# First attention of an eight-core transformer kernel: the causal mask added in bands on three column tiles, one clearing product per bank, and the output product one step later

## The chip, the cores and the metric

The kernel runs on the eight cores of one Trainium2 chip, one launch, each core with its own program order over the same code. The metric is the device time in microseconds of the slowest core. A core has TensorE (PE, with its weight loads PEld), VectorE (DVE), ScalarE (ACT), GpSimd (POOL) and SyncE (SP, which issues nearly all transfers).

## The reference

Two transformer layers over x (32 batches, 100 rows, 256 columns). The change lies in the first layer's self-attention, whose core is

```python
h = _layernorm(x, axis=-1)
q, k, v = h @ Wq.T + bq, ctx @ Wk.T + bk, ctx @ Wv.T + bv      # 16 heads of 16 columns, ctx cut to 100 rows
logits = einsum('bhqd,bhkd->bhqk', q, k) / sqrt(16)
logits = where(tril(ones(100, 100)), logits, -inf)             # causal
logits = where(mask[:, None, None, :] != 0, logits, -inf)      # padded keys
context = einsum('bhqk,bhkd->bhqd', softmax(logits), v)
x = x + tanh(g_xattn[0]) * (context @ Wo.T + bo)
```

Behind it come a quantised feed-forward, a second attention and a second feed-forward, which the change leaves alone. Every core does all 32 batches of the first attention (the quantised feed-forward needs a maximum over all of them) and four batches of the second.

## The kernel before

`stage_attn0` is hand-scheduled: each engine has its instruction order written out, with semaphores between engines. Its main loop makes 34 steps t; step t finishes the softmax of batch t, starts the scores of batch t+1, weights the values of batch t-1, and normalises the rows of batch t-2. A batch has two halves h of eight heads.

What a batch passes through, by the names in the code:

- `scores(t, h)` on TensorE: two banks of `SC` (tile b_S), four heads of 100x100 each. `masked` first adds the mask to the bank by one 400-column product (`ones_ident` times `pad_rhs`, causal part and padded keys), with start=True, and then adds four 100-column products, one a head, of K=96 rows (bf16 parts of q and k stacked, `qs` and `ks`).
- `greatest(t, h)` on VectorE: the maximum of each row (reduce), and two short instructions that write its negative in two bf16 parts into `minus`. It signals `minus_ready`.
- `turn_minus(t, h)` on TensorE turns these, and `place_minus(t, h)` on ScalarE copies them into the rows of `qs` behind the stack (two instructions, tile b_qs).
- `shifted(t, r)`, r = 0 to 3, on TensorE: the scores again, turned, less the maximum, in one of three banks `ST`: one 400-column mask product and four 100-column products.
- `exps(t, r)` on ScalarE: `p`. `weighted_v(t, h)` on TensorE: 16 heads, each on one of four 32-column tiles, into `OP` (b_O). ScalarE copies that to `o_sb`.
- `turn_o(t)` on TensorE into bank `M_`; VectorE divides by the row sums (`on`); `turn_rows(on)` on TensorE; ScalarE copies the high part (`onT_high`), VectorE the low part (`onT_low`), `out_product(t)` on TensorE (six 256-column products into `M_`); VectorE makes `x1` (b_xb) and its variance; GpSimd the reciprocal root (`rstd`); ScalarE the normalised rows `xn`; `turn_rows(xn)` on TensorE; ScalarE copies them out (`xnT`, `turned_rows`); VectorE takes the row maximum (`absmax`).

All of `turn_o`, both `turn_rows` and `out_product` write the one bank `M_`, so they and their readers take turns: `turn_o` waits for the `x1` of the batch before, and `onT_low` waits for the `xnT` copy of the same step (`dve.wait_ge(xnT_ready, t - 1)`).

Between these lie the pieces, the projections for the batches that come later: per group of four batches K0, K1, V0, V1, X0, X1, Q0, Q1, all through one bank `PJ`, two a step (`between(t, 1, piece)` and `between(t, 3, piece)`) for t below 24. So steps repeat in fours: a K step (t % 4 = 0), a V step, an X step (transposes only), a Q step. With V1, ScalarE also normalises the next group's input rows (four instructions, tile b_rows); with Q1, VectorE also makes the low part of the next context (`c_below`, tile w_gate_low) and two statistics. From t = 24 the pieces are weight transposes and the second attention's keys and values.

The mask: SP loads row T of `pad_rhs` and `pad_lhs` for every batch, and GpSimd fills the other rows once. Order of TensorE in a step before: weighted_v, turn_minus(t,1), shifted(t,0), shifted(t,1), scores(t+1,0), piece, turn_o(t-1), shifted(t,2), shifted(t,3), turn_rows(xn), turn_rows(on), turn_minus(t+1,0), scores(t+1,1), piece, out_product(t-1).

## Time and profile before

| | us |
|---|---|
| median of 3 runs (632.44 to 633.21) | 633.09 |
| profiled execution | 633.0 |
| its span on the slowest core (core 7; the others' 624.0 to 630.9) | 631.2 |
| weighted_v of the first attention, first to last start | 63.3 to 328.6 |

The profiled execution's time is 1.8 us over its span and within 0.1 us of the median. The trace is that of core 7.

### The profile page before, as it was taken

The page shows a single profiled execution, that of the slowest core. Times are in us where ns is not written, and L with a number is a line of the kernel's source. Part 1 is how long each engine was busy: PE and PEld are TensorE (multiplying, and loading weights), DVE is VectorE, ACT ScalarE, POOL GpSimd, SP SyncE. Part 2 cuts the span into 40 slices and gives each one's busy share as a digit, 9 for nine tenths or more (in the row PEclk, how much of TensorE's full clock was granted, in tenths as well). Part 3 has the DMA queues.
Part 4 walks back from the last instruction along what each step waited for, and adds up shares of the span by engine and source line. Part 5 has one row for each costly group of instructions (what it writes and reads, how often), then busy time and mean ns, then how long its engine had stood idle before and what let it go on. Part 6 is the DMA issues. An engine that isn't in the chain of part 4 may idle for free. (4 is left out here: it accounts for less than half of the span.)

```text
span 631.2 us, 13528 instructions; the slowest of 8 cores (624.0 to 631.2 us)
## 1 busy us (share of the span) xinstructions
PE 499.2 (79%) x4915; PEld 427.2 (68%) x4915; DVE 459.9 (73%) x1045; ACT 412.0 (65%) x714; POOL 182.2 (29%) x231
## 2 busy tenths in 40 slices
PE   2759998989999999889996999998820018898884
PEld 2646887778888888767764999997720018476662
DVE  3626698998888887657664586399998975767962
ACT  3334877777878878776661475389995965366560
POOL 2311426668586766311211000300000002602000
PEclk9886999999999999999999899999985558768996
DMA  5799787877676757641624400000033026674000
GB/s 132 156 183 191 179 190 194 201 167 162 145 154 145 158 123 156 145 79 35 152 64 109 151 1 0 26 19 0 2 84 92 0 41 114 131 144 91 9 9 13
DMA packets 48109, 65.44 MB, mean 104 GB/s; under 512 B 15494, under 2 KB 44523, under 8 KB 46091
## 3 DMA queue, kind: packets, MB, share of 16 engines
q1 hardware_dynamic: 46555, 63.29, 45.3%
q10 hardware_dynamic: 1488, 1.29, 0.8%
q8 instruction: 40, 0.66, 0.5%
q14 instruction: 26, 0.21, 0.2%
HBM read 46.57 MB, written 17.95 MB: 102 GB/s over the span
## 5 line engine op out<-in xcount | busy, mean ns | idle before, releaser
L952 DVE TENSOR_REDUCE b_S<-b_S 100x8 f32<-100x800 f32 x64 | 63.7, 995 | 25.1 <-PE b_S L556 25.1
L764 ACT CAST b_qs<-b_ST 16x400 bf16<-16x400 f32 x128 | 56.0, 483 | 39.3 <-PE b_ST L583 38.5
L773 ACT ACTIVATE b_p<-b_ST 100x400 f32<-100x400 f32 x128 | 57.3, 500 | 5.3 <-PE b_ST L556 4.6
L73 PE MATMUL c_P<-up,late 128*128 128x400 f32 x288 | 54.8, 347 | 6.6 <-ACT up L1247 6.6
L73 PEld LDWEIGHTS c_P<-up,late 128*128 128x128 f32 x288 | 51.8, 188 | 9.4 <-ACT up L1247 9.3
L73 PE MATMUL c_P<-up,w_gate_high 128*128 128x400 f32 x192 | 51.8, 351 | 1.1 <-DVE up L1329 1.1
L1110 POOL TENSOR_TENSOR b_rstd<-b_ve,neg_half 100x1 f32<-100x1 f32 x32 | 17.8, 557 | 110.5 <-DVE b_ve L1013 110.5
L556 PEld LDWEIGHTS b_S<-b_ks,b_qs 96*100 96x100 bf16 x512 | 43.0, 128 | 6.2
L553 PE MATMUL b_S<-b_pad_rhs,ones_ident 101*100 101x400 bf16 x128 | 43.7, 341 | 4.0 <-issue 4.0
L556 PEld LDWEIGHTS b_ST<-b_qs,b_ks 112*100 112x100 bf16 x512 | 42.5, 127 | 6.0
L556 PE MATMUL b_S<-b_ks,b_qs 96*100 96x100 bf16 x512 | 45.4, 211 | 0.0
L556 PE MATMUL b_ST<-b_qs,b_ks 112*100 112x100 bf16 x512 | 44.9, 210 | 0.0
L553 PE MATMUL b_ST<-causal_rhs,b_pad_lhs 101*100 101x400 bf16 x128 | 43.3, 338 | 0.0
L86 PE MATMUL c_P<-ident,part 128*128 128x128 f32 x5 | 1.8, 393 | 52.4 <-DVE part L1422 32.8
L1903 DVE CUSTOM_DVE_ANT_0 h_biased<-h_S,late 100x361 f32<-100x361 f32 x64 | 32.4, 528 | 12.1 <-PE h_S L1615 11.9
L1995 POOL TENSOR_TENSOR h_rstd<-h_ve,neg_half 100x1 f32<-100x1 f32 x4 | 2.6, 646 | 127.3 <-DVE h_ve L117 127.3
L73 PEld LDWEIGHTS c_P<-up,w_gate_high 128*128 128x128 f32 x192 | 36.5, 193 | 1.7 <-DVE up L1329 1.7
L86 PEld LDWEIGHTS c_P<-ident,part 128*128 128x128 f32 x5 | 0.7, 171 | 53.5 <-DVE part L1422 33.2
L1247 ACT ACTIVATE gate<-c_P,scale 128x800 f32<-128x800 f32 x24 | 22.3, 929 | 22.1 <-PE c_P L73 22.1
L73 PE MATMUL c_P<-up,w_gate_low 128*128 128x400 f32 x96 | 33.6, 350 | 0.0
L1833 ACT ACTIVATE h_p<-h_p 121x600 f32<-121x600 f32 x24 | 16.9, 704 | 22.7 <-DVE h_p L1922 22.5
L605 PE MATMUL b_O<-b_p,b_va 100*17 100x100 f32 x1024 | 28.2, 250 | 0.0
(343 smaller groups left out, 1600.5 us busy)
## 6 DMA issues: line engine op xcount, KB each, us to landing
b_qs<-scratch_q SPq DMA_DIRECT2D x16, 400.0 KB, 7.9
scratch_k<-b_kp SPq DMA_DIRECT2D x8, 600.0 KB, 5.3
b_ks<-scratch_k SPq DMA_DIRECT2D x8, 600.0 KB, 7.4
scratch_q<-b_qp SPq DMA_DIRECT2D x7, 600.0 KB, 3.7
b_ks<-scratch_k SPq DMA_DIRECT2D x8, 400.0 KB, 8.6
b_qs<-scratch_q SPq DMA_DIRECT2D x16, 200.0 KB, 5.2
scratch_xn1T<-xnT SPq DMA_DIRECT2D x28, 100.0 KB
up<-scratch_xn1T SPq DMA_DIRECT2D x7, 400.0 KB, 6.5
```

The costliest lines, as they stand in the source:

```text
L73: last = nc.tensor.matmul(out, left[a](c), right[b](c), start=(n == 0), stop=(n == len(terms) - 1))
L553: nc.tensor.matmul(out[0:T, 0:4 * T], lhs, rhs[:, :, :].rearrange("p a n -> p (a n)"), start=True, stop=False, skip_group_check=True)
L556: last = nc.tensor.matmul(out[0:T, j * T:(j + 1) * T], left(heads + j), right(heads + j), start=False, stop=True, skip_group_check=True)
L605: last = nc.tensor.matmul(OP[r:r + DV, g * T:(g + 1) * T], va[t // G % VSLOTS][0:T, t % G, head, :], p[2 * h + j // QUARTER][:, j % QUARTE ...
L764: nc.scalar.copy(qs[t // G % 2][STACK:ROWS, HALF * h + 4 * b:HALF * h + 4 * b + 4, t % G * T:(t % G + 1) * T], ST[(4 * t + 2 * h) % len(ST ...
L773: nc.scalar.activation(p[r][:, :, :].rearrange("p j n -> p (j n)"), ST[n % len(ST)][0:T, 0:4 * T], ACT.Exp).then_inc(p_ready, 1)
L952: dve.tensor_reduce(top.rearrange("p (a j) -> p a j", a=2), SC[:, :, 0:4 * T].rearrange("p a (j n) -> p a j n", n=T), AX_X, ALU.max)\
L1110: pool.tensor_tensor(rstd[:, :], ve[:, :], keep["neg_half"][0:T, 0:1], ALU.pow).then_inc(pow1, 1)
L1247: nc.scalar.activation((gate, up)[phase][:, m:m + 2, cols(group(phase, t))], P_[:, j % BANKS:j % BANKS + 2, 0:GT], ACT.Abs if phase and t ...
L1833: nc.scalar.activation(p[i % NP][:, :, :], p[i % NP][:, :, :], ACT.Exp).then_inc(p_ready, 1)
L1903: dve.tensor_tensor_reduce(biased[j % 2][:, :], SC[j % 2][:, 0:S], bias[0:T, HALF * h + j, 0:S], 1.0, -3.0e38, ALU.add, ALU.max, top[h][:, ...
L1995: pool.tensor_tensor(rstd0[:, :], ve0[:, :], keep["neg_half"][0:T, 0:1], ALU.pow).then_inc(rstd0_ready, 1)
```

## The change

The 400-column mask products go. The causal mask is now added in two ways. Marks: 13 more rows behind the 96 of the stack (`PLAIN` = 109; `ROWS` = 125 with the maxima's rows) hold a row for padded keys, which SP loads from a scratch tensor with each group's `ks`, and pairs of rows for the edges in EDGES, which mask whole blocks and the last four places. Bands: what is left is added by three products a bank (`edges`), of 100 rows by 32 columns by 4x32 moving columns, on column tiles 0, 32 and 64. The first head's product of a bank has start=True, the others don't. The order of all engines changes with it: edges come behind further plain products, weighted_v behind shifted_edges(t,1), out_product(t-2) into the middle of step t, turn_rows(xn) to its end, and on the other engines what hangs on these.

```diff
+EDGES = (32, 64, 96, 97, 98, 99)
+MARKS = 2 * len(EDGES) + 1
...
+    PLAIN = STACK + MARKS
+    ROWS = PLAIN + 2 * HALF
...
-        p = ring("p", 4, [T, QUARTER, T])
+        p = ring("p", 6, [T, QUARTER, T])
...
-                def masked(out, lhs, rhs, heads, left, right):
-
-                    nc.tensor.matmul(out[0:T, 0:4 * T], lhs, rhs[:, :, :].rearrange("p a n -> p (a n)"),
-                                     start=True, stop=False, skip_group_check=True)
+                def plain(out, heads, left, right):
                     for j in range(4):
-                        last = nc.tensor.matmul(out[0:T, j * T:(j + 1) * T], left(heads + j), right(heads + j),
-                                                start=False, stop=True, skip_group_check=True)
+                        nc.tensor.matmul(out[0:T, j * T:(j + 1) * T], left(heads + j), right(heads + j),
+                                         start=j == 0, stop=False, skip_group_check=True)
+
+                def edges(out):
+
+                    for r in range(0, 96, 32):
+                        edge = slice(T - 32 - r, T - r)
+                        last = nc.tensor.matmul(out[r:r + 32, 0:4 * T].rearrange("p (a n) -> p a n", a=4)[:, :, edge],
+                                                keep["ones_ident"][0:T, r:r + 32],
+                                                keep["causal_rows"][:, edge].rearrange("p (a n) -> p a n", a=1)
+                                                .to_broadcast([T, 4, 32]),
+                                                start=False, stop=True, tile_position=(0, r), skip_group_check=True)
                     return last
...
-                    wait_from_one(pe, top_ready, 2 * t + h)
...
+                    wait_from_one(pe, minus_ready, 2 * t + h)
...
+                    if main:
+                        turn_minus(t, 1)
+                        shifted_plain(t, 0)
+                        shifted_plain(t, 1)
+                    if ahead:
+                        scores_plain(t + 1, 0)
+                    if main:
+                        shifted_edges(t, 0)
+                        shifted_edges(t, 1)
                     if tail:
                         weighted_v(t - 1, 0)
                         weighted_v(t - 1, 1)
+                    if ahead:
+                        scores_edges()
+                    if behind and t <= B:
+                        out_product(t - 2)
...
                     if main:
-                        shifted(t, 2)
-                        shifted(t, 3)
+                        shifted_plain(t, 2)
+                        shifted_plain(t, 3)
+                    if ahead:
+                        turn_minus(t + 1, 0)
+                        scores_plain(t + 1, 1)
+                    if main:
+                        shifted_edges(t, 2)
+                        shifted_edges(t, 3)
+                    if ahead:
+                        scores_edges()
...
+                for u in range(2):
+                    sp.dma_start(ks[u][PLAIN:ROWS, :, :].bitcast(U16), ap["select_bits"]).then_inc(select_here, 16)
                 sp.wait_ge(mask_neg, 1)
-                load_pads(0)
+                sp.dma_start(dram["pads"].rearrange("g (b n) -> (g b) n", b=G), pads[:, :]).then_inc(pads_stored, 16)
```

In the prologue SP issues five more loads (the marks of `ks` and `qs` for both buffers, 12 and 13 rows of 16x400 bf16, and `turned_marks`), and no `load_pads`; the eight fills by GpSimd are gone.

TensorE over one X step of the loop, before (from weighted_v to the second half's shifted; a row with x is a run of equal instructions):

```order
L605 MATMUL b_O<-b_p,b_va 17x100 x16
L583 MATMUL b_ST<-ones_ident,b_minus 112x100
L553 MATMUL b_ST<-causal_rhs,b_pad_lhs 100x400
L556 MATMUL b_ST<-b_qs,b_ks 100x100 x4
L553 MATMUL b_S<-b_pad_rhs,ones_ident 100x400
L556 MATMUL b_S<-b_ks,b_qs 100x100 x4
...
L86 MATMUL b_M<-ident,b_o_sb 100x128 x4
```

The same engine in the changed kernel, from the end of an X step to the first half of the Q step behind it:

```order
L88 MATMUL b_M<-ident,b_xn 128x100 x2
L599 MATMUL b_ST<-ones_ident,b_minus 125x100
L555 MATMUL b_ST<-b_qs,b_ks 100x100 x8
L555 MATMUL b_S<-b_ks,b_qs 100x100 x8
L562 MATMUL b_ST<-causal_rows,ones_ident 32x4x32 x6
L624 MATMUL b_O<-b_p,b_va 17x100 x16
L562 MATMUL b_S<-causal_rows,ones_ident 32x4x32 x6
L75 MATMUL b_M<-wo_high,b_onT_high 100x256
...
L88 MATMUL b_M<-ident,b_o_sb 100x128 x4
```

The scores b_S are complete only behind weighted_v, and the output product now stands between them and turn_o (b_M<-b_o_sb) of the same step.

ScalarE at the end of a V step, before (b_p is exps, b_qs place_minus, b_rows the next group's input):

```order
L773 ACTIVATE b_p<-b_ST 100x400 [waits b_pv_mm,b_st_mm] x2
L833 CAST b_onT_high<-b_M 128x200 [waits b_onT_mm]
L780 COPY xnT<-b_M 128x200 [waits b_xnT_mm]
L764 CAST b_qs<-b_ST 16x4x100 [waits b_m_mm]
L764 CAST b_qs<-b_ST 16x4x100
L721 ACTIVATE b_rows<-b_x,b_off,b_rstd 100x256 [waits b_piece_mm,b_rstd0]
L721 ACTIVATE b_rows<-b_x,b_off,b_rstd 100x256 x3
```

and in the changed kernel:

```order
L804 ACTIVATE b_p<-b_ST 100x400 [waits b_pv_mm,b_st_mm] x2
L867 CAST b_onT_high<-b_M 128x200 [waits b_onT_mm]
L817 ACTIVATE b_xn<-b_xb,b_off,b_rstd 100x256 [waits b_xnT_mm,b_rstd]
L795 CAST b_qs<-b_ST 29x4x100 [waits b_m_mm]
L795 CAST b_qs<-b_ST 29x4x100
L752 ACTIVATE b_rows<-b_x,b_off,b_rstd 100x256 [waits b_piece_mm,b_rstd0]
L752 ACTIVATE b_rows<-b_x,b_off,b_rstd 100x256 x3
L811 COPY xnT<-b_M 128x200 [waits b_xnT_mm]
```

The normalised rows b_xn moved in front of b_qs, and the xnT copy behind the piece's work.

VectorE from the end of a Q step into the K step, before:

```order
L1036 TENSOR_REDUCE absmax<-b_xn 100x1 [waits b_xn]
L1044 TENSOR_TENSOR b_onT_low<-b_M,b_onT_high 128x200 [waits b_xnT,b_onT]
L952 TENSOR_REDUCE b_S<-b_S 100x8 [waits b_minus,b_s_mm]
...
L874 SCALAR_TENSOR_TENSOR b_qrest<-b_PJ,bq_sb,b_qp 128x400 [waits b_lo,b_hi]
L851 TENSOR_TENSOR w_gate_low<-c_first,w_gate_high 128x800 [waits b_c_high]
L885 BN_STATS b_st<-x_first 100x6 [waits b_x_loaded0]
L885 BN_STATS b_st<-x_first 100x6
L1005 SCALAR_TENSOR_TENSOR b_xb<-b_M,gates,b_xb 100x256 [waits b_xb,b_y_mm]
...
L952 TENSOR_REDUCE b_S<-b_S 100x8 [waits b_minus,b_s_mm]
```

and in the changed kernel:

```order
L990 TENSOR_REDUCE b_S<-b_S 100x8 [waits b_minus,b_s_mm]
...
L1078 TENSOR_TENSOR b_onT_low<-b_M,b_onT_high 128x200 [waits b_xnT,b_onT]
L1082 TENSOR_REDUCE absmax<-b_xn 100x1 [waits b_xn]
L912 SCALAR_TENSOR_TENSOR b_qrest<-b_PJ,bq_sb,b_qp 128x400 [waits b_lo,b_hi]
L889 TENSOR_TENSOR w_gate_low<-c_first,w_gate_high 128x800 [waits b_c_high]
L923 BN_STATS b_st<-x_first 100x6 [waits b_x_loaded0]
L923 BN_STATS b_st<-x_first 100x6
L990 TENSOR_REDUCE b_S<-b_S 100x8 [waits b_minus,b_s_mm]
...
L1044 SCALAR_TENSOR_TENSOR b_xb<-b_M,gates,b_xb 100x256 [waits b_xb,b_y_mm]
```

The reduce b_S of the next batch now stands in front of x1 (b_xb), and onT_low, with its wait for xnT, behind the step's second reduce.

## Rows read from the trace of the kernel before

**Rows 1.** Windows, X, Q, K, V step: length; busy PE, PEld, DVE, ACT, POOL; clock; DMA.

```profile
205.99:213.32 7.33, 6.76 (x98) 5.57 (x97) 5.45 (x14) 6.58 (x16) 5.52 (x7) 1.00 0.90 154
213.32:221.32 8.00, 7.89 (x101) 7.03 (x100) 7.01 (x20) 6.01 (x15) 6.87 (x9) 1.00 0.58 159
221.32:229.93 8.61, 7.94 (x102) 7.05 (x101) 8.07 (x24) 6.81 (x15) 4.11 (x8) 1.00 0.71 139
229.93:238.55 8.62, 8.53 (x113) 7.71 (x112) 6.82 (x17) 7.08 (x16) 5.99 (x7) 1.00 0.36 109
```

**Rows 2.** Timeline, TensorE, X step: start, us, engine, line, instruction, run length.

```profile
205.19 0.28 PE L73 MATMUL b_M<-wo_high,b_onT_high 128*100 128x256 f32 x1
...
205.99 0.88 PE L605 MATMUL b_O<-b_p,b_va 100*17 100x100 f32 x32
206.80 0.25 PE L583 MATMUL b_ST<-ones_ident,b_minus 100*112 100x100 bf16 x1
...
207.06 0.35 PE L556 MATMUL b_ST<-b_qs,b_ks 112*100 112x100 bf16 x4
207.24 0.34 PE L553 MATMUL b_ST<-causal_rhs,b_pad_lhs 101*100 101x400 bf16 x1
...
208.32 0.52 PE L86 MATMUL b_PJ<-ident,b_rows 100*128 100x100 f32 x4
209.32 0.64 PE L86 MATMUL b_M<-ident,b_o_sb 128*100 128x128 f32 x4 [0.48 <-ACT b_o_sb L818]
209.80 0.33 PE L553 MATMUL b_ST<-causal_rhs,b_pad_lhs 101*100 101x400 bf16 x1
```

**Rows 3.** Timeline, VectorE, X step, then from a Q step into a K step.

```profile
208.52 1.00 DVE L952 TENSOR_REDUCE b_S<-b_S 100x8 f32<-100x800 f32 x1 [1.07 <-PE b_S L556]
...
221.35 0.63 DVE L874 SCALAR_TENSOR_TENSOR b_qrest<-b_PJ,bq_sb,b_qp 128x400 f32<-128x400 f32 x1
221.90 0.98 DVE L851 TENSOR_TENSOR w_gate_low<-b_c,w_gate_high 128x800 fp32r<-128x800 f32 x1
222.80 0.75 DVE L885 BATCH_NORM_STATS2 b_st<-b_x 100x6 f32<-100x256 f32 x2
223.46 0.47 DVE L1005 SCALAR_TENSOR_TENSOR b_xb<-b_M,gates,b_xb 100x256 f32<-100x256 f32 x1
...
224.72 1.00 DVE L952 TENSOR_REDUCE b_S<-b_S 100x8 f32<-100x800 f32 x1
...
226.04 0.25 DVE L1023 RECIPROCAL b_rsum<-b_M 100x16 f32<-100x16 f32 x1
...
226.66 0.62 DVE L874 SCALAR_TENSOR_TENSOR b_krest<-b_PJ,bk_sb,b_kp 128x400 f32<-128x400 f32 x1
...
227.69 0.41 DVE L1036 TENSOR_REDUCE absmax<-b_xn 100x1 f32<-100x256 f32 x1
228.06 0.37 DVE L1044 TENSOR_TENSOR b_onT_low<-b_M,b_onT_high 128x200 fp32r<-128x200 f32 x1
```

**Rows 4.** Timeline, ScalarE, from a V step into an X step, then a Q step.

```profile
204.65 2.08 ACT L721 ACTIVATE b_rows<-b_x,b_off,b_rstd 100x256 f32<-100x256 f32 x4
207.09 0.87 ACT L764 CAST b_qs<-b_ST 16x400 bf16<-16x400 f32 x2 [0.36 <-PE b_ST L583]
207.99 0.90 ACT L773 ACTIVATE b_p<-b_ST 100x400 f32<-100x400 f32 x2
208.77 0.50 ACT L818 COPY b_o_sb<-b_O 128x400 f32<-128x400 f32 x1
...
217.00 0.59 ACT L709 ACTIVATE b_qp<-b_PJ,bq_sb 128x400 bf16<-128x400 f32 x1 [0.40 <-PE b_PJ L73]
217.49 0.59 ACT L825 ACTIVATE b_xn<-b_xb,b_off,b_rstd 100x256 f32<-100x256 f32 x1
...
218.81 0.33 ACT L833 CAST b_onT_high<-b_M 128x200 fp32r<-128x200 f32 x1
```

**Rows 5.** Window of the prologue, columns as in the first group.

```profile
30.00:45.00 15.00, 10.02 (x57) 8.90 (x56) 5.43 (x13) 5.70 (x11) 3.17 (x4) 0.87 0.97 166
```

**Rows 6.** Timeline, TensorE, the first scores of the prologue.

```profile
46.93 0.34 PE L553 MATMUL b_S<-b_pad_rhs,ones_ident 101*100 101x400 bf16 x1 [4.00 <-issue]
```

**Rows 7.** Window of step 29, where the pieces are the second attention's.

```profile
298.12:308.67 10.55, 9.61 (x106) 7.66 (x105) 6.73 (x18) 6.14 (x14) 3.06 (x4) 1.00 0.55 134
```

More of the change, by code:

```diff
@@ L216, in stage_attn0 @@
             "c_loaded", "k_stored", "q_stored", "ks_loaded", "qs_loaded")]
-        pad_loaded, stored = [[sem(f"{n}{u}") for u in range(SLOTS)] for n in ("pad_loaded", "stored")]
+        stored = [sem(f"stored{u}") for u in range(SLOTS)]
+        pads_stored = sem("pads_stored")
         (piece_mm, hi_ready, rest_ready, mid_ready, lo_ready, v_ready, turned, stats0, aggr0, var_eps0, rstd0_ready, xn0_ready,
@@ L585, in turn_minus, with shifted_plain @@
                         .then_inc(m_mm, 1)
-                def shifted(t, r):
+                def shifted_plain(t, r):
                     n = 4 * t + r
@@ L655, in _ @@
                         weighted_v(t - 1, 1)
+                    if ahead:
+                        scores_edges()
+                    if behind and t <= B:
+                        out_product(t - 2)
                     if t == B:
                         piece(NPIECES - 2)
-                    if main:
-                        turn_minus(t, 1)
-                        shifted(t, 0)
-                        shifted(t, 1)
-                    if ahead:
-                        scores(t + 1, 0)
                     between(t, 0, piece)
@@ L678, in _ @@
                         pe.wait_ge(on_ready, t)
-                    if behind and t != B:
+                    if t > B:
                         turn_rows(xn, xn_ready, t - 2, C * T, xnT_mm)
@@ L682, in _ @@
                         turn_rows(on, on_ready, t - 1, 0, onT_mm)
-                    if ahead:
-                        turn_minus(t + 1, 0)
-                        scores(t + 1, 1)
                     between(t, 3, piece)
+                    if behind and t < B:
+                        turn_rows(xn, xn_ready, t - 2, C * T, xnT_mm)
                     if t == B:
                         stream_ones(nc, SC[:, 0, 0:4 * T], keep["ones_ident"], 6)
-                    if tail:
                         out_product(t - 1)
@@ L821, in _ @@
                         turned_rows(t - 3)
[L822 to L826 removed]
+                    if t >= B:
+                        normalise_rows(t)
                     if main:
@@ L834, in _ @@
                             .then_inc(onT_ready, 1)
-                    if behind and t != B:
+                    if behind and t < B:
+                        normalise_rows(t)
+                    if t > B:
                         turned_rows(t - 2)
@@ L839, in _ @@
                     between(t, 3, piece)
+                    if behind and t < B:
+                        turned_rows(t - 2)
                     if t == 0:
@@ L1000, in _ @@
                     main, ahead, tail, behind = t < B, t < B - 1, 0 < t <= B, t > 1
+                    if ahead:
+                        greatest(t + 1, 0)
                     if behind:
@@ L1033, in _ @@
                         between(t, 1, next_rows)
-                    if behind:
-                        dve.wait_ge(xn_ready, t - 1)
-                        dve.tensor_reduce(keep["absmax"][0:T, t - 2:t - 1], xn[:, :], AX_X, ALU.max,
-                                          apply_absolute_value=True).then_inc(absmax, 1)
                     if t == B:
@@ L1040, in _ @@
                     between(t, 2, whole)
+                    if ahead:
+                        greatest(t + 1, 1)
                     if tail:
@@ L1045, in _ @@
                                           ALU.subtract).then_inc(onT_low, 1)
-                    if ahead:
-                        greatest(t + 1, 1)
+                    if behind:
+                        dve.wait_ge(xn_ready, t - 1)
+                        dve.tensor_reduce(keep["absmax"][0:T, t - 2:t - 1], xn[:, :], AX_X, ALU.max,
+                                          apply_absolute_value=True).then_inc(absmax, 1)
                     between(t, 3, whole)
@@ L1127, in _ @@
                         between(t, 2 * half, piece)
+                        if half == 0 and t > 1:
+                            pool.wait_ge(var_eps, t - 1)
+                            wait_from_one(pool, xn_ready, t - 2)
+                            pool.tensor_tensor(rstd[:, :], ve[:, :], keep["neg_half"][0:T, 0:1], ALU.pow).then_inc(pow1, 1)
+                            pool.wait_ge(pow1, t - 1)
+                            pool.tensor_scalar(off[:, :], mv[:, 0:1], rstd[:, 0:1], -1.0, ALU.mult, ALU.mult)\
+                                .then_inc(rstd_ready, 1)
                         between(t, 2 * half + 1, piece)
@@ L2119, in host_arrays @@
     chosen = np.arange(2 * HALF)[:, None, None] % HALF == np.arange(H)[None, :, None] % HALF
+    place = np.arange(T)
+    bits = lambda rows: (np.ascontiguousarray(rows, np.float32).view(np.uint32) >> 16).astype(np.uint16)
+    is_query = np.stack([place >= 0] + [place >= T - e for e in EDGES] + [place >= e for e in EDGES])
+    is_key = np.stack([place >= e for e in EDGES] + [place >= T - e for e in EDGES])
+    a["query_marks"] = np.tile(bits(is_query), (1, G))
+    a["key_marks"] = np.tile(bits(np.where(is_key, NEG, 0.0)), (1, G))
+    a["turned_marks"] = rows(bits(is_query).T)
     a["select_bits"] = np.where(np.broadcast_to(chosen, (2 * HALF, H, GT)), 0x3F80, 0).astype(np.uint16)
```

112 lines of the change are left out of this document (48 added, 64 removed).

## The prediction

> **What bounds the kernel now.** I read the windows first, step by step, then the timelines of TensorE, VectorE and ScalarE over the same steps. The loop repeats in groups of four steps; an X, Q, K and V step take 7.33, 8.00, 8.61 and 8.62 us, 32.56 together, and TensorE is busy in 31.12 of them, VectorE in 27.35, ScalarE in 26.48 [rows 1]. The reader is to see that TensorE is the bound, at a granted clock of 1.00, but with little under it: VectorE has 5.2 us of room in four steps and ScalarE 6.1, and both are in-order engines whose work hangs on TensorE's and on each other's. Where TensorE does wait, it is just for these: 0.48 us in the X step for the o_sb copy, because ScalarE comes late out of the four b_rows instructions of the V step [rows 2, 4]. So the question for the change is what the order of the waits allows, not what TensorE saves.
>
> **What TensorE saves.** Four 100-column products, 400 columns, take 0.18 us (207.06 to 207.24) [rows 2], and turn_minus with one mask product 0.26 (206.80 to 207.06), so a mask product costs 0.18 and a turn_minus 0.08. Eight mask products a step go: 1.44 us. K grows from 96 and 112 to 109 and 125 rows: no more columns, so I count nothing for it. In their place come 24 edge products a step of 128 columns. The trace has none of these. Bounds for a bank of three: side by side, 128 columns, 0.06 us; one after the other, 384 columns, 0.17. The nearest row is weighted_v, also on 32-column tiles: 32 in 0.81 us, 0.025 each [rows 2]. I take three times that, 0.075 a bank, 0.60 a step (bounds 0.46 to 1.38). Going over to column tiles costs something too: from the first product of out_product to weighted_v are 0.80 us, its 6x256 columns are worth 0.69, so 0.11 is the way in, and I take 0.10 for the way out, inside weighted_v's 0.81. A second such stretch a step adds 0.2. Net 1.44 - 0.60 - 0.20 = 0.64 us a step, 2.6 in four: a stream of 28.5.
>
> **What the new order makes of it.** I lay one step out from two points: b, where TensorE begins shifted_plain(t,0), and c, where it begins turn_o.
>
> From b to c: four plain banks 0.72, way in 0.11, two banks of edges 0.15, weighted_v 0.71 without its way out, two banks of edges 0.15: the scores are ready at b+1.84. VectorE starts its reduce 0.20 behind TensorE's last product (208.32 to 208.52), and the reduce now stands in front of x1: reduce with its two short instructions 1.32 (224.72 to 226.04), x1 0.47 [rows 3], handing on to TensorE 0.05 (o_sb ends at 209.27, turn_o starts at 209.32) [rows 2, 4]. turn_o needs x1, because both use M_: c = b+3.88. TensorE itself is there at b+1.84+0.10+0.69 and the piece: 3.15 in an X step (piece 0.52), 3.71 in K and Q (6x400 columns, 1.08), 4.01 in V (12x256 columns, 1.38). So c is b+3.88, in V b+4.01.
>
> From c to the next b: turn_o 0.48 (209.32 to 209.80), two plain banks 0.36, turn_minus 0.08, two plain banks 0.36, way in 0.11, the first bank of edges 0.075: 1.47. ScalarE follows 0.20 later and runs, in its order, two exps 0.78 (207.99 to 208.77), onT_high 0.23, xn 0.49 (0.33 and 0.59 long [rows 4], a tenth of which overlaps, as 217.00 to 217.49 shows for a 0.59), and place_minus 0.87; its result frees shifted_plain(t+1,0) at c+4.09. Before, xn stood in front of the exps and TensorE had the rest of the step between the exps and the next shifted.
>
> A step so takes 7.97 us, a V step 8.10, four 32.0: with nothing late, 0.55 less than now.
>
> Two things are late. **V into X.** Behind place_minus (c+4.04) ScalarE has b_rows, 2.08, and only then the xnT copy, 0.33 (as long as onT_high, the same shape): c+6.45. onT_low waits for it, and behind onT_low on VectorE stand absmax, the piece's evacuation and the next reduce: 6.50, +0.28 (onT_low 0.37 with a tenth overlapped), +0.37, +0.55 (221.35 to 221.90, a Q piece, for V's): free at c+7.70. The scores are there at the next b+2.04, which is c+6.13: 1.57 late, and x1, turn_o and the rest with them. **Q into K.** xnT is done at 4.04+0.49+0.33 = 4.86, VectorE goes on at 4.91, 5.19, 5.56, 6.11, and then has c_below 0.90 and two statistics 0.66 [rows 3]: c+7.67, 1.54 late. After K and X it is free at 6.11, in time. Before, VectorE had x1 first and xnT right behind onT_high, and did all this in TensorE's shadow.
>
> Four steps: 3 x 7.97 + 8.10 + 1.57 + 1.54 = 35.1 against 32.56, so +2.55; the steps 2 to 23 are 5.5 groups: **+14.0 us**.
>
> The steps 28 to 31 have long pieces and TensorE is busy in 9.61 of 10.55 [rows 7]; there the 0.64 counts, four times: -2.6 (bounds 0 and -5). In 24 to 27 I count nothing. **Prologue:** SP loads 25 rows of 12.8 KB twice, 0.64 MB, which at 166 GB/s is 3.9 us on queues that are 0.97 busy [rows 5], ahead of the keys and queries for which TensorE waits 4.00 us [rows 6]. Between 0 and 3.9 I take 1.5; the fills by GpSimd and the small pad loads that go are off that path. The p ring of six and the padded keys by one load a group I count at nothing: the ring only keeps exps(t,0) from waiting for weighted_v, which now comes later, and SP issues fewer loads than before.
>
> Sum: the profiled execution's 633.0 (its span 631.2 and 1.8 around it; median 633.09) + 14.0 - 2.6 + 1.5 = **646**.
>
> Of the engines that empty PSUM, VectorE is the busier, 27.35 us in four steps, and ScalarE has 26.48 [rows 1]. The Trainium skill, TensorEngine Tiling (Array Packing), Performance Considerations, PSUM Bottleneck, says that tiling makes TensorE faster but not the emptying of PSUM, which may become the bottleneck. Read as a bound by busy time, its rule would not bind here, 27.35 being under TensorE's new 28.5, and the sum by it would be the first rival's below, 610; by the waits it is 646.
>
> **The rivals.** *The stream sets the step (faster).* If every wait falls in TensorE's shadow, four steps take 28.5: -4.06 x 5.5 = -22.3, with -2.6 and +1.5: 610. For it speaks the room of VectorE and ScalarE; against it the path b to c to b, 7.97 without any piece in it. *Nothing late (faster).* If xnT, behind the piece on ScalarE, does not hold VectorE up, four steps take 32.0: -3.0 - 2.6 + 1.5: 629. The mechanism has one place, the wait of onT_low, and one price, 3.1 us in four steps; it decides at 0.75 us: below that the kernel is faster, above slower. For it: before, b_rows' lateness costs TensorE no more than 0.48 [rows 2]. Against: the xnT copy did not stand behind b_rows then. *One of the two late alone (slower):* 637. *Edges one after the other (slower).* Then a bank costs 0.17, and b to the next b has five of them in its path: 0.48 a step in 30 steps, +14: 660. *It does nothing:* the savings and the waits cancel, between 632 and 634.
>
> **How the numbers follow.** My sum 0.48 (its own range 638 to 654); one late alone 0.06; edges one after the other 0.12; cancels 0.06; nothing late 0.20; the stream 0.08. The time is that of the likeliest, 646. The range leaves out the stream, and the upper part of the serial edges: 624 to 657. Faster by over 0.2% (which is about what a measurement of this kernel can tell from no change) 0.28, within 0.2% 0.06, slower 0.66.
>
> **What the changed profile would show.** Six edges of two banks in 0.15 us, not 0.35. turn_o waiting for VectorE's b_xb in K, X and Q steps, about 1.3 us more in X and K. shifted's first product waiting for ScalarE's b_qs in all. onT_low waiting for ScalarE's xnT, about 1 us after a Q step's second reduce and 3 us in a V step. Groups of four near 35 us, TensorE's share of the loop near 0.8. The loop's start up to 4 us later. I am wrong if VectorE's reduce in K and X steps follows TensorE's last edge within 0.3 us: then nothing is late. A granted clock below 1.00 in the loop would make it worse than the sum.

## The result and the profile after

The changed kernel takes 686.83 us (median of 5 runs, 682.98 to 706.67) against 633.09 of the kernel before (632.44 to 634.59 beside it): **1.0825 times as long, 95% interval 1.0775 to 1.0876**. The forecast was 646, 624 to 657: the direction was right, the size was not. The ratios here and below leave out runs that one die's lower clock made clearly longer, as the highest here; milder ones stay in, most of all among the runs of the kernel before with medians of 640.37 and 640.59, and make the ratios to these about half a per cent low. The profiled execution took 686.83; its slowest core is core 6 with a span of 685.0 (before: core 7, 631.2).

The page of the changed kernel: its span, TensorE's granted clock in 40 slices in tenths, and three groups (busy us, mean ns, then idle time in front of them and what ended most of it):

```profile
span 685.0 us, 14459 instructions; the slowest of 8 cores (672.6 to 685.0 us)
...
PEclk9968897797987989987799999999997555968996
...
L555 PE MATMUL b_S<-b_ks,b_qs 109*100 109x100 bf16 x512 | 40.7, 231 | 12.5 <-issue 12.4
L1078 DVE TENSOR_TENSOR b_onT_low<-b_M,b_onT_high 128x200 fp32r<-128x200 f32 x32 | 11.7, 367 | 55.4 <-ACT xnT L811 55.0
...
L88 PE MATMUL b_M<-ident,b_o_sb 128*100 128x128 f32 x128 | 22.1, 301 | 19.0 <-DVE b_xb L1044 16.1
```

Two of the waits that were forecast are there (onT_low for xnT, turn_o for x1). The first line was not forecast: the scores wait 12.4 us for nothing that a semaphore of an engine explains ("issue"). And the clock in the loop's slices is 7 to 9 tenths.

The windows of an X, Q, K and V step, columns as in [rows 1], which they answer:

```profile
195.67:209.18 13.51, 9.28 (x117) 7.72 (x119) 7.38 (x19) 8.18 (x20) 6.93 (x8) 0.66 0.68 129
209.18:219.29 10.11, 9.77 (x120) 8.59 (x123) 5.80 (x16) 5.45 (x13) 4.86 (x6) 0.77 0.28 75
219.29:229.11 9.82, 8.12 (x121) 6.61 (x123) 8.15 (x25) 6.80 (x16) 4.63 (x8) 1.00 0.79 138
229.11:237.47 8.36, 7.98 (x133) 7.39 (x135) 6.12 (x16) 6.23 (x15) 7.04 (x8) 1.00 0.46 137
```

41.80 us for four, against 32.56 in [rows 1] and 35.1 forecast. The V step, at a clock of 1.00, is 0.26 shorter than before and has TensorE busy 0.55 less. X and Q carry the loss, and there the mean granted clock is 0.66 and 0.77. Over the span: the steps 3 to 23 last 222.5 us (79.00 to 301.53), before 174.7 (79.18 to 253.89), +47.8; the steps 24 to 27 +8.4, 28 to 31 -0.1; everything else, -2.3.

That X step on TensorE (the same view as [rows 2]; piece work left out):

```profile
195.76 0.86 PE L624 MATMUL b_O<-b_p,b_va 100*17 100x100 f32 x31
196.44 0.28 PE L562 MATMUL b_S<-causal_rows,ones_ident 100*32 100x128 bf16 x6
197.97 0.36 PE L75 MATMUL b_M<-wo_high,b_onT_high 128*100 128x256 f32 x1 [1.25 <-DVE b_onT_low L1078]
...
200.71 1.06 PE L88 MATMUL b_M<-ident,b_o_sb 128*100 128x128 f32 x4 [1.25 <-DVE b_xb L1044]
201.56 0.90 PE L555 MATMUL b_ST<-b_qs,b_ks 125*100 125x100 bf16 x8
...
206.24 0.90 PE L555 MATMUL b_ST<-b_qs,b_ks 125*100 125x100 bf16 x8 [0.31 <-ACT b_qs L795]
208.31 0.90 PE L555 MATMUL b_S<-b_ks,b_qs 109*100 109x100 bf16 x8 [1.17 <-issue]
```

Three waits of over 1 us in one step. Up to 198.90 the granted clock is 1.00, from there to 209.18 its mean is 0.56, most of it at the lower of the two levels (1.2 GHz; the full one is 2.4): turn_o's four products take 0.85 (200.71 to 201.56) where [rows 2] has 0.48.

What VectorE, ScalarE and SP do there, one fence each:

```profile
197.55 0.37 DVE L1078 TENSOR_TENSOR b_onT_low<-b_M,b_onT_high 128x200 fp32r<-128x200 f32 x1 [3.77 <-ACT xnT L811]
...
198.76 0.99 DVE L990 TENSOR_REDUCE b_S<-b_S 100x8 f32<-100x800 f32 x1
...
200.07 0.48 DVE L1044 SCALAR_TENSOR_TENSOR b_xb<-b_M,gates,b_xb 100x256 f32<-100x256 f32 x1
```

```profile
195.18 1.57 ACT L752 ACTIVATE b_rows<-b_x,b_off,b_rstd 100x256 f32<-100x256 f32 x3
196.77 0.33 ACT L811 COPY xnT<-b_M 128x200 f32<-128x200 f32 x1
```

```profile
197.12 0.38 SPq L410 DMA_DIRECT2D scratch_xn1T<-xnT  x1
197.60 1.86 SPq L100 DMA_DIRECT2D b_qs<-scratch_q  x4
```

The first two are the forecast's "V into X", as laid out: xnT behind b_rows, onT_low, absmax and the piece behind it, the reduce 2.2 us after its scores (2.0 more than the usual 0.2; forecast 1.57). The third shows the step that the forecast missed. SP issues the store of the turned rows at 197.12, the moment xnT is done, and only then the four loads of the next group's queries. The last of them lands at 208.21; the scores that need it start at 208.31, after a wait of 1.17 us. On this core it happens four times between 160 and 300, with waits of 1.02, 1.17, 2.40 and 2.67 us, each ended 0.1 us behind the last load's landing.

### The profile page after: what moved, and what is told of

The parts are those of the page before. It is cut to its first block and busy times, and to the rows that moved or that the text cites. A ratio compares the mean times of both kernels' runs of the same rounds, so it can differ in the third digit from the quotient of the medians.

```text
span 685.0 us, 14459 instructions; the slowest of 8 cores (672.6 to 685.0 us)
## 1 busy us (share of the span) xinstructions
PE 517.5 (76%) x5427; PEld 443.4 (65%) x5427; DVE 459.8 (67%) x1044; ACT 412.9 (60%) x714; POOL 177.6 (26%) x223
## 5 line engine op out<-in xcount | busy, mean ns | idle before, releaser
L795 ACT CAST b_qs<-b_ST 29x400 bf16<-29x400 f32 x128 | 56.0, 483 | 10.7 <-PE b_ST L599 9.2
L555 PE MATMUL b_S<-b_ks,b_qs 109*100 109x100 bf16 x512 | 40.7, 231 | 12.5 <-issue 12.4
L1078 DVE TENSOR_TENSOR b_onT_low<-b_M,b_onT_high 128x200 fp32r<-128x200 f32 x32 | 11.7, 367 | 55.4 <-ACT xnT L811 55.0
L555 PE MATMUL b_ST<-b_qs,b_ks 125*100 125x100 bf16 x512 | 38.9, 225 | 8.6 <-ACT b_qs L795 7.9
L555 PEld LDWEIGHTS b_S<-b_ks,b_qs 109*100 109x100 bf16 x512 | 35.2, 148 | 13.4 <-issue 13.4
L555 PEld LDWEIGHTS b_ST<-b_qs,b_ks 125*100 125x100 bf16 x512 | 35.3, 141 | 11.9 <-issue 11.7
L624 PE MATMUL b_O<-b_p,b_va 100*17 100x100 f32 x1024 | 36.8, 284 | 0.0
L88 PE MATMUL b_M<-ident,b_o_sb 128*100 128x128 f32 x128 | 22.1, 301 | 19.0 <-DVE b_xb L1044 16.1
L88 PEld LDWEIGHTS b_M<-ident,b_o_sb 128*100 128x100 f32 x128 | 15.5, 141 | 24.9 <-issue 20.1
```

The costliest lines, as they stand in the source:

```text
L88: return nc.tensor.matmul(out, in_, ident, start=True, stop=True, is_transpose=True)
L555: nc.tensor.matmul(out[0:T, j * T:(j + 1) * T], left(heads + j), right(heads + j), start=j == 0, stop=False, skip_group_check=True)
L624: last = nc.tensor.matmul(OP[r:r + DV, g * T:(g + 1) * T], va[t // G % VSLOTS][0:T, t % G, head, :], p[(4 * t + 2 * h + j // QUARTER) % le ...
L795: nc.scalar.copy(qs[t // G % 2][STACK:ROWS, HALF * h + 4 * b:HALF * h + 4 * b + 4, t % G * T:(t % G + 1) * T], ST[(4 * t + 2 * h) % len(ST ...
L1078: dve.tensor_tensor(onT[1][:, :, :], M_[:, 0:C * T].rearrange("p (c n) -> p c n", c=C), onT[0][:, :, :], ALU.subtract).then_inc(onT_low, 1)
```

## The experiments

My theory after the result: two late inputs, the xnT copy behind b_rows and the query loads behind the store, make TensorE wait, and the waits make its clock fall, which costs as much again. Rivals: the edges on column tiles are slow; the order as such can't be met; the clock alone is the loss. The ratios are to runs of the kernel before made beside each on the same chip (their medians differ, 633.0 to 640.6, so neither times nor ratios tell differences under 1%; there the traces of the steps are read). The last two columns are ranges over the eight cores of the profiled execution; "lower level" is the time in the steps 3 to 23 at a granted clock of one half.

| kernel | us | ratio, 95% interval | steps 3 to 23, us | lower level, us |
|---|---|---|---|---|
| before | 633.09 | 1 | 174.6 to 174.9 | 0 |
| changed | 686.83 | 1.0825 (1.0775 to 1.0876) | 214 to 223 | 37 to 65 |
| filler products | 685.42 | 1.0786 (1.0726 to 1.0846) | 212 to 221 | 24 to 44 |
| whole mask, new order | 688.33 | 1.0823 (1.0790 to 1.0856) | 215 to 219 | 24 to 31 |
| output product in its old place | 647.12 | 1.0161 (1.0117 to 1.0205) | 179 to 188 | 0 to 10 |
| bands alone, old order | 643.99 | 1.0111 (1.0075 to 1.0147) | 176 to 182 | 3 to 10 |
| store last | 675.20 | 1.0601 (1.0510 to 1.0692) | 201 to 203 | 17 to 27 |
| rows first | 672.28 | 1.0553 (1.0482 to 1.0625) | 197 to 204 | 20 to 34 |
| both | 662.13 | 1.0371 (1.0277 to 1.0465) | 187 to 191 | 6 to 14 |
| both, whole mask | 663.09 | 1.0472 (1.0438 to 1.0505) | 191 to 197 | 0 to 7 |
| whole mask, old order | 634.96 | 0.9976 (0.9932 to 1.0019) | 173.5 to 174.4 | 0 |
| bands twice, old order | 645.35 | 1.0184 (1.0149 to 1.0218) | 181 to 185 | 0 to 7 |
| bands where TensorE is full | 634.46 | 1.0013 (0.9990 to 1.0035) | 173.4 to 174.9 | 0 to 3 |
| the same, late steps only | 635.29 | 0.9947 (0.9908 to 0.9987) | 173.2 to 174.1 | 0 |

**Filler products in TensorE's waits.** Products of 400 columns into a bank that is free at that point, four to six ahead of the waits for x1, onT_low and the query loads:

```diff
+def fill(t, n):
+    for _ in range(n):
+        nc.tensor.matmul(ST[(4 * t + 2) % len(ST)][0:96, 0:4 * T], keep["ones_ident"][:, 0:96], row, ...)
+if 10 < t < W_FIRST // 2 - PIECES and t % G == 3:
+    fill(t, 5)    # ahead of scores_plain(t + 1, 0)
```

> The changed kernel with TensorE kept busy in its longest waits: products of 400 columns into a free bank, four ahead of out_product and six ahead of turn_o in X steps, five ahead of turn_o in K steps, five ahead of the scores in Q steps. They compute nothing that is used and stay within the waits. Theory A (the waits cost 28 us over the steps 3 to 23, the stream saves about 12, and the other 32 us of the loss are TensorE at its lower clock level, which the waits bring on): the loop's granted clock goes back above 0.95 and the time to 645 to 660. Theory B (the clock is a bystander, the waits alone make the loss): it stays within 5 us of 687.

The time at the lower level went down by a third (mean of the cores 53.5 to 34.8 us), and the kernel's time stayed, as the second expectation had it. The fillers stand in TensorE's own order and delay what is behind them where an input is not late, and twice as much where they run at 1.2 GHz; that this is what took the gain away is my reading, not tested. Inconclusive on the clock.

**One whole mask product in the new order.** The three edges of a bank become one product of 400 columns:

```diff
-for r in range(0, 96, 32):
-    last = nc.tensor.matmul(out[r:r + 32, ...][:, :, edge], ..., tile_position=(0, r), ...)
+return nc.tensor.matmul(out[0:T, 0:4 * T], keep["ones_ident"][0:T, :], <causal_rows, four heads>, ...)
```

> The changed kernel, the three edge products of a bank replaced by one 400-column product of the whole causal mask in the same place: no column tiles but weighted_v's. Theory A (the order makes the waits): 5 to 20 us slower than the change, as five of these banks lie in each step's path and each gets 0.1 us longer, less a second way into column tiles. Theory T (the products on column tiles, and going over to them, are what costs): well under 687, 660 or less.

The same time, with no column tiles in the scores at all. So the edges are not what makes the new order slow. They are not without effect in it: the time at the lower level is 27.3 us (mean of the cores) with the whole mask and 53.5 with the edges, which takes away what their shorter stream saves.

**The output product in its old place**, with xn, xnT, x1 and the reduces where they were; bands, and weighted_v behind the shifted edges, stay:

```diff
-if behind and t <= B:
-    out_product(t - 2)
 ...
+if tail:
+    out_product(t - 1)
```

> The changed kernel with out_product, the normalised rows and what hangs on them back in the order of before on all engines (out_product(t-1) at the step's end, xnT right behind onT_high, x1 ahead of the reduce); bands, marks and weighted_v behind the shifted edges stay. Theory A: the waits on onT_low and b_xb are gone, the clock holds, TensorE's stream is 0.4 to 0.6 us a step shorter than before: 615 to 632. Theory T: still above 650.

647.12: of the 54 us that were lost, about 40 go with "one step later". Below 632, as expected, it is not.

**The bands alone**, everything else in the order of before (edges behind the plain products of the same half):

```diff
 if main:
     turn_minus(t, 1); shifted_plain(t, 0); shifted_plain(t, 1)
 if ahead:
     scores_plain(t + 1, 0)
 if main:
     shifted_edges(t, 0); shifted_edges(t, 1)
```

> Only the bands and marks: order of all engines as before, the edges right behind the plain products of the same half. Theory A: no new wait, three more ways into column tiles a step, so 0.2 to 0.4 us a step less: 622 to 632. Theory T: 650 or more.

643.99, 8 us more than the kernel before beside it (636.04), where 622 to 632 had been expected: the bands cost something in the order of before too. On this kernel's core 0, where a step begins:

```profile
187.01 0.88 PE L624 MATMUL b_O<-b_p,b_va 100*17 100x100 f32 x32
189.38 0.23 PE L599 MATMUL b_ST<-ones_ident,b_minus 100*125 100x100 bf16 x1 [1.49 <-issue]
189.50 0.54 PE L555 MATMUL b_ST<-b_qs,b_ks 125*100 125x100 bf16 x8
189.88 0.54 PE L555 MATMUL b_S<-b_ks,b_qs 109*100 109x100 bf16 x8
190.35 0.29 PE L562 MATMUL b_ST<-causal_rows,ones_ident 100*32 100x128 bf16 x6
190.48 0.28 PE L562 MATMUL b_S<-causal_rows,ones_ident 100*32 100x128 bf16 x6
```

and two of its windows, columns as in [rows 1]:

```profile
190.70:194.10 3.40, 3.40 (x18) 3.23 (x16) 1.50 (x4) 2.22 (x5) 3.23 (x4) 0.50 0.07 22
194.10:197.82 3.72, 3.64 (x43) 3.08 (x41) 3.56 (x10) 2.87 (x8) 1.51 (x2) 1.00 0.26 55
```

The edges of two banks start 0.13 us apart; eight plain products take 0.38 (189.50 to 189.88), and the first edge comes 0.47 after the second eight began, so the way in is about 0.1. But TensorE stands 1.49 us in front of turn_minus with nothing to wait for that another engine gives, and 1.3 us later its clock is at the lower level: this Q step takes 10.81 us where [rows 1] has 8.00. Such waits are looked at below, with the bands twice.

**Store last.** SP's store(t-2) goes behind the step's own parts, so that the query loads no longer stand behind xnT:

```diff
-if t > 1:
-    store(t - 2)
 between(t, 2, piece)
 between(t, 3, piece)
+if t > 1:
+    store(t - 2)
```

> The changed kernel with one edit in SP's queue: store(t-2) is issued behind the step's parts instead of ahead of them, so that the q loads no longer stand behind a wait for xnT. Theory of the blocked queue: the waits of the scores of each fourth step (12.4 us in all on the slowest core) go, and with the half-level clock that follows them some 10 to 20 us: 668 to 677 us. Rival, the waits of the order: scores were only the last of several late inputs in that step, the next one (the minus rows, xnT) is behind them, and the time stays within 2 us of the changed kernel, 683 to 689.

675.20: 11 to 14 us less, as the blocked queue's theory had it. No core has a wait of the scores over 0.25 us left. In the same place of the loop SP issues the loads ahead of the store, 12.6 us before the scores that need them, which follow without a wait (the second fence; there would be a bracket at its end):

```profile
184.51 1.71 SPq L100 DMA_DIRECT2D b_qs<-scratch_q  x4
188.85 0.38 SPq L410 DMA_DIRECT2D scratch_xn1T<-xnT  x1
```

```profile
197.12 0.61 PE L555 MATMUL b_S<-b_ks,b_qs 109*100 109x100 bf16 x8
```

Its four steps (X, Q, K, V) show what the late rows cost when the loads are in time; X is at a clock of 0.99:

```profile
225.24:235.09 9.85, 6.33 (x117) 5.25 (x119) 6.28 (x17) 7.42 (x19) 4.58 (x7) 0.99 0.85 198
235.09:244.63 9.54, 9.20 (x121) 8.00 (x123) 6.79 (x19) 6.06 (x15) 7.14 (x9) 0.83 0.20 44
244.63:254.35 9.72, 8.10 (x121) 6.61 (x123) 8.04 (x25) 6.80 (x16) 5.90 (x9) 1.00 0.71 110
254.35:262.70 8.35, 7.97 (x133) 7.38 (x135) 6.12 (x16) 6.24 (x15) 6.09 (x7) 1.00 0.44 118
```

**Rows first.** ScalarE writes xnT ahead of the quarter's piece work:

```diff
-between(t, 3, piece)
 if behind and t < B:
     turned_rows(t - 2)
+between(t, 3, piece)
```

> The changed kernel with one edit on ScalarE: the turned rows of x (xnT) of batch t-2 are written ahead of the quarter's piece work (b_rows, xn0) instead of behind it. Theory of the late row write (VectorE's onT_low stood idle for 55 us in all behind xnT): the V, X and Q steps shorten, 41.8 us of four steps become about 38 to 39, TensorE's clock falls less often, and the time comes to 655 to 670 us. Rival, the blocked queue (SP's store of batch t-2 holds back the q loads): the Q steps keep their 1.0 to 2.7 us wait for scores, the time stays above 672. Rival, the order as such (b to c to b of 7.97 is not reached with anything moved): above 680, as the changed kernel.

672.28, 14.6 us less, at the bound between the two expectations: both mechanisms are at work, and the wait of the scores stays, 0.4 to 1.9 us on its slowest core. The copy now stands ahead of b_rows (first fence, ScalarE), and the same place in the loop has onT_low waiting 1.32 in place of 3.77 (second fence, VectorE):

```profile
221.93 0.33 ACT L811 COPY xnT<-b_M 128x200 f32<-128x200 f32 x1
222.15 2.08 ACT L752 ACTIVATE b_rows<-b_x,b_off,b_rstd 100x256 f32<-100x256 f32 x4
```

```profile
222.36 0.37 DVE L1078 TENSOR_TENSOR b_onT_low<-b_M,b_onT_high 128x200 fp32r<-128x200 f32 x1 [1.32 <-ACT xnT L811]
```

**Both edits.**

> Both edits: the row write first on ScalarE and the store last on SP. If the two late inputs make the loss, the steps come to about 36 us for four, the half-level stretches nearly go, and the time is 640 to 660 us. If they are only two of several, each covered by the next, the time is 660 to 680. If the order itself is what TensorE's clock can't stand, it stays above 680.

662.13: the two late inputs make about half of the loss, and are two of several (the second expectation). Four steps (X, Q, K, V) in which its clock does not fall:

```profile
185.80:194.56 8.76, 6.11 (x116) 5.26 (x118) 6.60 (x18) 7.32 (x18) 4.62 (x5) 1.00 1.01 220
194.56:202.80 8.24, 7.85 (x120) 6.55 (x122) 6.74 (x19) 5.97 (x15) 6.44 (x9) 1.00 0.42 93
202.80:212.05 9.25, 7.87 (x121) 6.57 (x123) 8.06 (x25) 6.83 (x16) 6.22 (x9) 1.00 0.76 143
212.05:220.41 8.36, 7.96 (x132) 7.38 (x134) 6.25 (x17) 6.25 (x15) 7.04 (x8) 1.00 0.44 109
```

34.61 us. With TensorE's program in the same order as in the changed kernel, its busy time in four steps falls from 35.14 us to 29.79 and its clock is 1.00: of the 7.19 us between 41.80 and 34.61, 5.35 is the same work at the lower level, and 1.84 is time waited. That most of the lower clock comes of the two late inputs is shown so: neither edit touches TensorE's program, and over the steps 3 to 23 the time at the lower level falls from 53.5 us (mean of the cores) to 11.2. What stays is 2.05 us more than before in four steps, and a clock that still falls now and then. Over the whole kernel the cores' mean span is still 27.0 us above before: 15.1 in the steps 3 to 23, 5.8 in 24 to 27, 1.7 in 28 to 31, 3.8 ahead of step 3.

**Both edits and the whole mask.**

> The changed kernel with the row write first, the store last, and one whole mask product of 400 columns a bank in the place of the three bands. Both late inputs alone left 660 us, 187 to 191 us for the steps 3 to 23 and 6 to 14 us of them at the half level. Theory of the stream (the shorter stream adds to the idle time that makes the clock fall): the half-level stretches go, the undisturbed four steps of about 34.6 us stay or grow by 0.3, and the time is 645 to 655 us. Rival, the idle stretches of the order alone make the clock fall (27 us of TensorE's gaps in these steps against 10): the clock falls as often, and the time is 658 to 668.

The clock went as the theory of the stream had it (no stretch at the lower level in the steps 3 to 23 on five cores), the time as its rival. The sum of four undisturbed windows, and a window in which the clock is low:

```profile
sum 35.69, PE 31.77 PEld 26.65 DVE 27.29 ACT 26.34 POOL 22.89; mean PE 7.94 PEld 6.66 DVE 6.82 ACT 6.59 POOL 5.72
```

```profile
285.25:297.27 12.02, 9.56 (x102) 7.77 (x101) 5.22 (x14) 6.75 (x16) 1.50 (x3) 0.78 0.76 164
```

The four steps take 1.08 more than with bands, and TensorE is busy 1.98 more (31.77 to 29.79), the order being the same; that the mask product is back in the path from b to b is the likely reason. So in the repaired new order the bands save about a quarter of a microsecond a step where the clock holds, and part of it is lost by the clock: over the steps 3 to 23 the cores' mean is 189.8 us with bands and 192.5 without, 2.7 less where 21 such steps would give 5.7, with 11.2 and 1.7 us at the lower level. In the steps 24 to 27 four of the eight cores still have such stretches; the step 25 above took 8.53 at 1.00 before.

**The whole mask in the old order**: the kernel of the bands alone with one mask product a bank. It keeps the rows of marks and the padded keys.

> The order of the kernel before, with the pad and the diagonal marks in the stack, and the causal mask as one whole product of 400 columns behind the plain products, in the place of the three bands: TensorE's stream is as long as before. Theory of the stream (the bands' shorter stream leaves TensorE more idle, and the granted clock falls for 3 to 10 us in the steps 3 to 23): no stretch below 1.00 in these steps, and 634 to 638 us, the kernel before. Theory of the column tiles or of the marks: low stretches of 3 to 10 us stay, and 641 to 648 us, as the bands alone.

As the theory of the stream had it: no stretch at the lower level on any core, and the time of the kernel before. The sum of four steps (X, Q, K, V), 32.56 in [rows 1]:

```profile
sum 32.35, PE 30.79 PEld 26.61 DVE 27.35 ACT 26.34 POOL 22.50; mean PE 7.70 PEld 6.65 DVE 6.84 ACT 6.59 POOL 5.62
```

Marks, the loads of the padded keys and the larger ring cost nothing that can be measured. In the traces this kernel is even a little shorter than before: 174.0 against 174.7 us in the steps 3 to 23 and 38.8 against 39.3 in 28 to 31 (means of the cores). What the bands cost in the old order, then, comes with their 24 products in the place of 8.

**The bands twice, in the old order**: the loop over the column tiles runs through twice, so the mask's entries are -2e30.

```diff
-for r in range(0, 96, 32):
+for r in (0, 32, 64, 0, 32, 64):
```

> The order of the kernel before with the bands issued twice over (the mask's entries are then -2e30 in place of -1e30, which the exponential takes to the same zero): by the rows of the bands alone (six bands 0.13 us) TensorE's stream grows by 0.52 us a step, back to about that of the kernel before, all of it on column tiles. Theory of the stream (what counts is how long TensorE stands idle): the half-level stretches of the bands alone (3 to 10 us) go, and the time is 634 to 640 us. Rival, the column tiles (products on 32 columns of the array are what lets the clock fall): the stretches stay or grow, and the time is 643 to 652.

Between the two: the stretches at the lower level got fewer (none on three cores), so column tiles don't make them by themselves; yet the time was 645, not 634 to 640. On core 4, with a clock of 1.00 throughout the loop, the steps 3 to 23 still took 182.4. There:

```profile
197.77 0.36 PE L624 MATMUL b_O<-b_p,b_va 100*17 100x100 f32 x7
199.57 0.76 PE L624 MATMUL b_O<-b_p,b_va 100*17 100x100 f32 x25 [1.44 <-issue]
```

weighted_v stops for 1.44 us after 7 of its 32 products, where no instruction has a wait in the program. The queue that brings TensorE's code points to the reason; its row in the bands twice, the bands alone and the whole mask, in this order:

```profile
q8 instruction: 50, 0.82, 0.6%
```

```profile
q8 instruction: 44, 0.72, 0.5%
```

```profile
q8 instruction: 40, 0.66, 0.5%
```

The columns are packets, MB and share: the code comes in pieces of 16 KB, 40 of them before and with the whole mask, 44 with bands, 50 with bands twice. A piece landed at 198.2, 1.4 us before weighted_v went on, and one at 188.0, 1.4 before the 189.38 above; nine such waits on these two cores each ended 1.3 to 1.6 us behind a landing. Waits of this kind (over 0.25 us, ended 1.2 to 1.7 us behind a landing, in the steps 1 to 31) add up to 0.6 to 4.4 us a core with the bands alone, 3.8 to 5.9 with the bands twice, and 0 in the kernel before and with the whole mask. The Trainium skill, Runtime: NRT & Kernel Launch, Instruction fetch mechanics, says that code is fetched in blocks of 16 KiB while the one before is executed, and that passing from one to the next is mostly hidden. The size agrees (0.72 MB in 44 packets); that it is hidden holds here for the kernel before and not for those with bands in the old order. That the fetch is the cause is inferred from times and counts; no run took the fetches away. It is not all that the bands twice cost: TensorE is busy 168.1 us in the steps 3 to 23 (mean of the cores) against 163.7 before, where the same had been expected.

**Bands only where TensorE is busy throughout** (old order; the whole mask elsewhere), and then the same without the steps 1, 5 and 9:

```diff
+def masks(t, out):
+    return edges(out) if t % G == 1 or t >= 28 else whole_mask(out)
```

> The order of the kernel before with the whole mask product, and the bands only in the steps in which TensorE is busy throughout (each fourth step, with the V pieces, and the steps from 28 on). The V steps had 8.53 of 8.62 us busy and took 8.42 to 8.55 with the bands; the steps 29 and 30 fell from 10.54 and 10.12 to 10.34 and 9.92. If the gain is had only there and no clock falls: 7 times 0.1 and 0.4 to 0.6 on the last steps, 1 to 2 us below the whole mask in the old order, 0.2 to 0.4% faster than the kernel before. Rival, the bands let the clock fall wherever they stand: 638 us or more.

> As the bands where TensorE is busy throughout, without the steps 1, 5 and 9: the whole mask product there, in the old order. In the kernel with bands in all of these steps, four of eight cores had one stretch of 3.4 us at the half level, in step 9, and needed 174.9 us for the steps 3 to 23 in place of 173.4. If these stretches came of the bands in step 9, no core shows one, the steps 3 to 23 take 173.4 to 174.0 on all cores (174.6 to 174.9 in the kernel before), the last steps keep their 0.4 us, and the ratio is 0.995 to 0.999. Rival, the stretches come wherever the bands stand next to a wait: one appears in another step, and the ratio is 1.000 to 1.004.

The first is the kernel before: 1.2 us gained in the loop on four cores, and one stretch of 3.4 us at the lower level, in step 9, on the other four. The second shows none on any core. Its ratio of 0.9947 is below what had been expected, and more than the traces bear out: its lowest run is 633.05 and that of the kernel before beside it 633.33. A V step and the step 29 of it, to be read beside [rows 1, 7]:

```profile
230.70:239.12 8.42, 8.20 (x129) 7.33 (x128) 6.85 (x17) 7.03 (x16) 6.03 (x7) 1.00 0.38 112
298.38:308.72 10.34, 9.40 (x122) 7.34 (x121) 6.78 (x18) 6.14 (x14) 3.06 (x4) 1.00 0.59 135
```

and a V step of the whole mask in the old order:

```profile
230.74:239.26 8.52, 8.43 (x113) 7.54 (x112) 6.78 (x17) 6.96 (x16) 6.03 (x7) 1.00 0.38 109
```

Beside the kernel before each of the first two is 0.2 us shorter, and the steps 3 to 23 by 0.6 to 1.6 on the cores, some 1.7 us or 0.3% with the last steps. But the whole mask alone has most of that: its V step is 0.1 shorter already, its step 29 takes 10.35 (median of the cores, before 10.54, here 10.33), and its steps 28 to 31 take 38.8 (before 39.3, here 38.9). To the bands themselves falls 0.1 us in each V step, and nothing in the last steps.

## Why the prediction was wrong, point by point

- **Edges, right; TensorE's saving, a little too high.** Two banks in 0.13 us (forecast 0.15), way in 0.10 (0.11). With both edits, bands against the whole mask, TensorE is busy 1.98 us less in four steps, 0.50 a step (forecast 0.64). Against the kernel before it is only 1.33 less (31.12 to 29.79; forecast 2.6), most of it in X and V, as the new order with the whole mask is busier than before (31.77). The rival of edges one after the other is out.
- **The path b to c to b, right within 0.3 us.** In a K step of the kernel with both edits the scores are done 1.8 behind b (forecast 1.84) and c to the next b is 4.3 (4.09); the V step took 8.36 (8.10).
- **V into X, right.** Forecast 1.57 late, 9.54 in all; with the loads in time, the X step took 9.85 at a clock of 0.99. **Q into K, right:** forecast 9.51, measured 9.72 there.
- **"SP issues fewer loads than before", costed at nothing: wrong, and the first step that failed.** I counted SP's loads, not its order. xnT moved to the end of the step, store waits for xnT, and behind it in SP's order stand the query loads: 11 to 14 us with the lower clock that follows (store last). The late xnT was followed to ScalarE and VectorE, and not to SP.
- **A clock of 1.00, the step that failed most.** The sum took all durations from a trace with a granted clock of 1.00 and the waits were added at their own length. The forecast said that a lower clock would make it worse, but gave it neither a price nor a chance. In four steps it cost 5.35 us of the 9.24 lost; the other 3.89 are waits less what TensorE saves, where 2.55 were forecast without the wait for the query loads. With loads in time and the clock at 1.00 the four steps would take about 35.8, by my estimate from the store-last windows (37.46 less the half of the Q step's 3.2 us at the lower level), against 35.1 forecast. So the path was nearly right, and the sum went wrong by what it left out.
- **Steps 24 to 27, costed at nothing: wrong, +8.4.** Stretches at the lower level lie here in every kernel of the new order, on some cores at least (10 to 17 us on each core of the changed kernel). What waits start them was not separated. **Steps 28 to 31, wrong:** -0.1, not -2.6. The new order itself costs 1.3 there (40.6 us with the whole mask in it, 39.3 before), and the bands just give that back (39.1); in the old order they save nothing against the whole mask (38.9 to 38.8). So the price of 0.64 a step, taken for steps in which TensorE is busy in 9.61 of 10.55 us, does not hold beside these pieces, and why was not tried.
- **Prologue, right:** the first scores start at 46.5 us, mean of the cores, before 44.9: +1.6, forecast 1.5. The value was picked between 0 and 3.9, and single cores lie from 44.2 to 48.8, so that it agrees so well is luck.
- **Code, not thought of:** the bands' 16 further products a step. In the old order the waits that end behind a landing of code make 0.6 to 4.4 us a core; in the changed kernel two cores have one such wait each, of 0.5 and 0.8 us, and six have none.

## What to carry to other kernels

When a step moves, follow every queue that waits for its result, the one that issues DMAs above all: a store that waits late holds back loads that have nothing to do with it. Where TensorE runs at nearly full, price a new wait as its length plus the slower clock behind it, which here was the larger part; and a saving on an engine that other engines pace is worth little: here 0.1 us of a V step in which TensorE has next to no idle time, and nothing elsewhere in the old order. Compare such a saving with a kernel that differs in it alone, and not only with the kernel before: the whole mask in the old order has most of what looked like the bands' gain. Many small products in place of one large one also lengthen the code.

## What the hardware showed that was not expected

- The granted clock of the changed kernel fell in the X step, in the second of two waits of 1.25 us, and stayed at the lower level into the Q step; there the same four products take 0.85 us for 0.48. The Trainium skill, TensorE: Matmul & The Clock Gate, HAM oscillation — how this bites in real kernels, describes a kernel whose clock falls anew in each round because each round waits for data. The windows agree in the main: over the steps 3 to 23 of this core the X steps have 0.66 to 0.91 and the Q steps 0.72 to 0.80, the K steps 1.00, the V steps 0.85 in the first two groups and then 1.00. But a wait alone does not decide it: one of 1.39 us in step 9 of the kernel before leaves the clock at 1.00, and one of 1.49 us in the bands alone is followed by a fall.
- 10% more code on TensorE (44 pieces for 40) came with waits for code, as far as times and counts can tell, in a loop of the old order that had none; in the new order, where TensorE waits for other things, hardly any are left.
